# First pair's residual accumulated in PSUM by TensorE, with dummy matmuls tied to other signals

**Profiler page.** The page is one execution under the profiler, slowest core; times in us unless marked ns, Lnnn a source line. Parts: engine busy times, 40 slices in busy tenths (PEclk is TensorE's granted clock), DMA queues, the critical chain, the costliest instruction groups (busy, mean ns, idle before and its releaser), DMA issues.

```text
span 251.6 us, 4315 instructions
## 1 busy us (share of the span) xinstructions
PE 237.5 (94%) x1392; PEld 200.7 (80%) x1395; DVE 139.3 (55%) x359; ACT 132.2 (53%) x246; POOL 151.6 (60%) x141
## 2 busy tenths in 40 slices
PE   5567999999999999999999999999999999999993
PEld 2424999997888878889878888898888888888883
DVE  4699875993479647973885482332324242424233
ACT  2786659544894578558736623353535343434411
POOL 5137852258866794687586224386868686768620
PEclk9887799999999999999999999999999999999998
DMA  6851661000605233060505100004142323500002
GB/s 199 250 159 45 174 177 50 3 3 3 171 17 133 78 81 109 15 188 15 168 16 145 44 3 0 0 0 126 67 118 74 99 89 79 189 5 0 3 0 85
DMA packets 38414, 19.97 MB, mean 79 GB/s; under 512 B 29944, under 2 KB 38392, under 8 KB 38392
## 3 DMA queue, kind: packets, MB, share of 16 engines
q1 hardware_dynamic: 37544, 19.27, 26.7%
q10 hardware_dynamic: 848, 0.43, 0.6%
HBM read 18.65 MB, written 1.05 MB: 78 GB/s over the span
## 4 chain that ended last, share of the span: by engine, by line
PE 74%; DVE 10%; issue 6%; POOL 3%; ACT 3%; DMA 1%; DVEq 0%; POOLq 0%; ACTq 0%
PE bank L793 45%; PE bank L833 23%; POOL t_lo L427 2%; PE bank L814 1%; PE bank L710 1%; DVE t_sb L1239 1%; DVE t_sb L1233 1%; DMA x_sb<-in_x_dram 1%; DVE bank L1058 1%; DVE state L1034 1%; DVE stats L990 1%; PE bank L731 1%; PE bank L734 1%; POOL wlo L396 1%; DVE inv L1076 1%
## 5 line engine op out<-in xcount | busy, mean ns | idle before, releaser
L427 POOL TENSOR_TENSOR t_lo<-t_sb,t_hi 128x512 fp32r<-128x512 f32 (+1 forms) x53 | 61.9, 1168 | 70.1 <-ACT t_hi L615 66.6
L793 PE MATMUL bank<-h_hi,whi 128*128 128x512 f32 (+1 forms) x216 | 85.1, 394 | 0.3
L396 POOL TENSOR_TENSOR wlo<-raw,whi 128x768 fp32r<-128x768 f32 x42 | 77.3, 1843 | 8.4 <-ACT whi L579 7.9
L793 PE MATMUL bank<-h_hi,wlo 128*128 128x512 f32 (+1 forms) x216 | 80.4, 372 | 0.0
L793 PE MATMUL bank<-h_lo,whi 128*128 128x512 f32 (+1 forms) x216 | 80.2, 371 | 0.0
L615 ACT ACTIVATE t_hi<-t_sb 128x512 fp32r<-128x512 f32 (+1 forms) x54 | 31.5, 584 | 81.7 <-DVE t_sb L1239 81.6
L1233 DVE TENSOR_TENSOR t_sb<-bank,s_sb 128x512 f32<-128x512 f32 (+1 forms) x54 | 34.0, 629 | 70.8 <-ACT s_sb L608 36.1
L833 PE MATMUL bank<-whi,t_hi 128*128 128x256 f32 x192 | 49.7, 290 | 0.1
L833 PE MATMUL bank<-wlo,t_hi 128*128 128x256 f32 x192 | 48.1, 282 | 0.0
L793 PEld LDWEIGHTS bank<-h_hi,wlo 128*128 128x128 f32 x216 | 41.2, 191 | 7.6
L793 PEld LDWEIGHTS bank<-h_hi,whi 128*128 128x128 f32 x216 | 41.7, 193 | 5.7 <-DVE t_sb L1239 0.4
(11 more groups left out here) (122 smaller groups left out, 184.0 us busy)
## 6 DMA issues: line engine op xcount, KB each, us to landing
raw<-in_L_ffn_w_gate_dram SPq DMA_DIRECT2D x14, 384.0 KB
raw<-in_L_ffn_w_up_dram SPq DMA_DIRECT2D x14, 384.0 KB
raw<-in_L_ffn_w_down_dram SPq DMA_DIRECT2D x42, 128.0 KB
out_dram<-x SPq DMA_DIRECT2D x4, 256.0 KB, 2.6
x_sb<-in_x_dram SPq DMA_DIRECT2D x1, 512.0 KB, 6.5
ctx_tile<-in_ctx_dram SPq DMA_DIRECT2D x4, 128.0 KB, 6.0
x_sb<-in_x_dram SPq DMA_DIRECT2D x1, 256.0 KB, 3.3
ctx_sb<-in_ctx_dram SPq DMA_DIRECT2D x1, 256.0 KB, 3.9
```

Source lines behind the costliest of these rows:

```text
L396: pool.tensor_tensor(split_view(wlo, slot, part), raw_parts(slot, part), split_view(whi, slot, part).bitcast(F32), ALU.subtract).then_inc( ...
L427: pool.tensor_tensor(t_lo[k % 2][:, c], t_sb[:, c], t_hi[k % 2][:, c].bitcast(F32), ALU.subtract).then_inc(t_lo_ready, 1)
L793: last = nc.tensor.matmul(ps[:, c], up_weight(w, slot, part, k, j), h[:, k, tokens], start=(i == 0), stop=(i == len(terms) - 1))
```

**Old kernel.**

| what | value |
|---|---|
| time, median of 3 runs | 253.32 us |
| the profiled execution | 253.34 us, span 251.6 us |
| PE (TensorE) busy | 237.5 us, 94% of the span |
| DVE (VectorE) busy | 139.3 us, 55% |
| ACT (ScalarE) busy | 132.2 us, 53% |
| POOL (GpSimd) busy | 151.6 us, 60% |
| mean granted TensorE clock | 0.977 of full speed |

**Reference program.**

```python
def reference(x, ctx, w, u, gate_w, w_gate, w_up, w_down):
    # mixing: k = layernorm(x), v = ctx; a decayed softmax-like average over the sequence
    x = x + wkv(w, u, layernorm(x), ctx)
    # experts on h = layernorm(x)
    h = layernorm(x)
    probs = softmax(h @ gate_w); weight, sel = top_k(probs, 8); weight /= sum(weight)
    # every expert takes at most 2 * T * 8 / 32 tokens, in order
    for e in experts:
        y_e = (silu(h_e @ w_gate[e]) * (h_e @ w_up[e])) @ w_down[e]
    return x + sum over chosen e of weight_e * y_e
```

**Modification.** A second constant, minus the identity (`neg_ident`), is built by GpSimd. For the first pair alone, TensorE writes x into PSUM bank 4 through a matmul with the identity (`begin_residual`, between the transposes of the two pairs), and later accumulates the four blocks of `mixed` times minus the identity onto it (`end_residual`, in place of the four transposes). VectorE's two additions for this pair are gone; its statistics read PSUM, ScalarE's normalisation reads PSUM, and ScalarE copies the sum into `x1` in SBUF behind the variance's signal (`keep_x1`). The numbers of dummies and the signals that they stand behind change: 4, 5, 3, 6, 3, 3, 2 in place of 1, 4, 6, 2, 2, 2.

```diff
@@ -99,6 +99,7 @@
 
 
         ident = sb("ident", [P, P])
+        neg_ident = sb("neg_ident", [P, P])
         ident_bf = sb("ident_bf", [P, P], BF16)
         ones_bf = sb("ones_bf", [P, P], BF16)
         earlier = sb("earlier", [P, P], BF16)
@@ -180,6 +181,8 @@
         def u_ps(k):
             return ring[(2 * k + 1) % 3]
 
+
+        first_x1_ps = bank[4][:].rearrange("p (t c) -> p t c", c=C)
 
         k_ps = [bank[2], bank[5], bank[5]]
         mixed_ps = k_ps
@@ -229,6 +232,7 @@
         h_normed, h_turned, h_hi_ready, h_lo_ready = sem("h_normed"), sem("h_turned"), sem("h_hi_ready"), sem("h_lo_ready")
         logits_ready, max_ready, expd_ready = sem("logits_ready"), sem("max_ready"), sem("expd_ready")
         mask_ready, ranks_ready, parts_ready, parts_turned, route_ready = sem("mask_ready"), sem("ranks_ready"), sem("parts_ready"), sem("parts_turned"), sem("route_ready")
+        x1_kept = sem("x1_kept")
         last_weighed, wide_ready, widened = sem("last_weighed"), sem("wide_ready"), sem("widened")
         h_hi_kept, h_lo_kept, counted = sem("h_hi_kept"), sem("h_lo_kept"), sem("counted")
         w_hi_ready, w_lo_ready = sem("w_hi_ready"), sem("w_lo_ready")
@@ -373,6 +377,7 @@
 
             pool.memset(ident[:], 0.0)
             pool.memset(ident_bf[:], 0.0)
+            pool.memset(neg_ident[:], 0.0)
             pool.memset(expert3[:], 0.0)
             pool.memset(zeros_bf[:], 0.0)
             pool.memset(ones_bf[:], 1.0)
@@ -383,6 +388,8 @@
                                pattern=[[-1, P]], channel_multiplier=1)
             pool.affine_select(out=earlier[:], in_=earlier[:], compare_op=ALU.is_gt, fill=0.0, base=0,
                                pattern=[[1, P]], channel_multiplier=-1)
+            pool.affine_select(out=neg_ident[:], in_=neg_ident[:], compare_op=ALU.not_equal, fill=-1.0, base=0,
+                               pattern=[[-1, P]], channel_multiplier=1)
             for part in range(3):
                 chain.link(pool.affine_select(out=expert3[:], in_=expert3[:], compare_op=ALU.not_equal, fill=1.0,
                                               base=-part * E, pattern=[[-1, E]], channel_multiplier=1))
@@ -517,7 +524,15 @@
                 norm_apply(u, x_sb, k_normed, u.first_norm)
 
             def norm_h(u):
-                norm_apply(u, x1, h_normed, u.second_norm)
+                norm_apply(u, first_x1_ps if u is first else x1, h_normed, u.second_norm)
+
+            def keep_x1():
+
+                act.wait_ge(var_ready, first.second_norm + 1)
+                for t in range(NT):
+                    last = nc.scalar.activation(x1[:, t, :].rearrange("p (c k) -> p c k", k=KT),
+                                                first_x1_ps[:, t, :].rearrange("p (k c) -> p c k", k=KT), ACT.Copy)
+                last.then_inc(x1_kept, 1)
 
             def begin_invert(u):
 
@@ -592,6 +607,7 @@
             for part in range(3):
                 split_high(0, part, 0)
             decay_factors(1, factors[1])
+            keep_x1()
             norm_h(first)
             begin_invert(second)
             take_h(first)
@@ -686,6 +702,21 @@
                             last = nc.tensor.transpose(to[:, at:at + P], rows[:, k, :], ident[:])
                     last.then_inc(turned, 1)
 
+            def begin_residual():
+                pe.wait_ge(x_landed[0], 32)
+                nc.tensor.matmul(first_x1_ps.rearrange("p t (k c) -> p t k c", k=KT), ident[:],
+                                 x_sb[:, 0:NT, :].rearrange("p t (c k) -> p t k c", k=KT), start=True, stop=False)
+
+            def end_residual():
+
+                pe.wait_ge(consts_ready, 2)
+                pe.wait_ge(mixed_ready, 1)
+                for t in range(NT):
+                    for k in range(KT):
+                        last = nc.tensor.matmul(first_x1_ps[:, t, k * P:(k + 1) * P], mixed[0][:, (k * NT + t) * P:(k * NT + t + 1) * P],
+                                                neg_ident[:], start=False, stop=(t == NT - 1 and k == KT - 1))
+                last.then_inc(mixed_turned, 1)
+
             def turn_mixed(u):
 
                 pe.wait_ge(mixed_ready, u.n + 1)
@@ -704,7 +735,8 @@
                     if isinstance(u.n, int) and u.n == 2:
                         pe.wait_ge(counted, 1)
                 for t in range(u.tiles):
-                    rows = normed[u.norm_slot(u.second_norm)][:, t, :].rearrange("p (c k) -> p k c", k=KT)
+                    rows = normed[u.norm_slot(u.second_norm)][:, t, :]
+                    rows = rows.rearrange("p (k c) -> p k c", k=KT) if u is first else rows.rearrange("p (c k) -> p k c", k=KT)
                     for k in range(KT):
                         at = (k * u.tiles + t) * P
                         last = nc.tensor.transpose(h_ps[u.slot][:, at:at + P], rows[:, k, :], ident[:])
@@ -904,17 +936,20 @@
             pe.sem_inc(down_done, 2)
             pe.wait_ge(consts_ready, 1)
             keep_clock(10)
-            for u in first_units:
-                turn_kv(u)
-            keep_clock(1)
+            turn_kv(first)
+            begin_residual()
+            turn_kv(second)
+            keep_clock(4)
             pe.wait_ge(inv_ready, 1)
-            keep_clock(4)
-            turn_mixed(first)
+            keep_clock(5)
+            pe.wait_ge(keys_ready, 2)
+            keep_clock(3)
+            end_residual()
             keep_clock(6)
             pe.wait_ge(var_ready, first.second_norm + 1)
-            keep_clock(2)
+            keep_clock(3)
             pe.wait_ge(rstd_ready, first.second_norm + 1)
-            keep_clock(2)
+            keep_clock(3)
             turn_h(first)
             keep_clock(2)
             logits(first_routed)
@@ -1119,7 +1154,9 @@
                 link_settled(last)
 
             def stats_h(u):
-                norm_stats(x1, u)
+                if u is first:
+                    dve.wait_ge(mixed_turned, 1)
+                norm_stats(first_x1_ps if u is first else x1, u)
 
             def h_low(u):
                 dve.wait_ge(h_hi_ready, u.n + 1)
@@ -1213,7 +1250,6 @@
             end_refine(first)
             mix(first)
             weighed = begin_sums(second)
-            add_mixed(first)
             stats_h(first)
             denominators(second)
             numerators(second, weighed)
@@ -1259,6 +1295,7 @@
                     dve.wait_ge(down_done, FIRST_STEPS + 2)
                 else:
                     dve.wait_ge(y_ready, 1)
+                    dve.wait_ge(x1_kept, 1)
                 add_output(0, q)
 
             third = later(2)
```

**Predicted.** TensorE is busy almost without a gap from about 30 us, so the start of the expert products sets the time. Gains of 0.65 + 0.5 = 1.15 us gave 252.2 us, range 251.4 to 253.2.

**After the run.** Run time stayed within half a per cent, down by 0.25%.

| | before | after |
|---|---|---|
| median time | 253.44 us (22 executions) | 252.84 us (22 executions) |
| ratio, 95% interval | | 0.9975 [0.9968, 0.9983] |
| span of the profiled execution | 251.6 us | 251.3 us |
| PE busy | 237.5 us | 238.8 us |
| DVE busy | 139.3 us | 138.6 us |

The kernel is 0.6 us faster: 253.44 x (1 - 0.9975) = 0.63, with the interval 0.43 to 0.81 us. That is a gain of about 0.25% (0.17% to 0.32%).

What follows compares the result with a forecast made beforehand.

Steps and rivals of the forecast that it cites:

- the likeliest class: Whole kernel: faster by over 0.3%, chance 0.58; within 0.3% had 0.32, slower 0.10.
- first step: TensorE, busy almost without a gap from about 30 us: the change gains what it moves the expert products' start by.
- VectorE's sums for the second pair: VectorE in the head: these sums, ending at 23.68 us and holding up h's low part, move forward by about 0.65 us.
- The clock holds, half of the logits' 1.01 us is saved: TensorE around the 22nd microsecond: clock stays up, somewhat more likely than not, saving 0.5 us of the low-part logits.
- The four matmuls with minus the identity should cost what the four transposes cost, 0.66 us: TensorE, first pair's residual: accumulating mixed by matmuls takes as long as the transposes it replaces, 0.66 us.
- GpSimd passes on only part of it: Head, before the norm: the deviation stands behind GpSimd's split of weights (ends 18.88 us), so the norm starts 0.55 us earlier.
- ScalarE's two copies: ScalarE in the head: its two copies fit beside GpSimd's work; no size given.
- The feared slower way: TensorE ahead of the residual: twelve dummies at half clock hold it up by about 1.5 us, giving 254.3 us.

**Why the prediction was right in its direction and about twice too large.**

The prediction was 252.2 us in a range of 251.4 to 253.2, the likeliest class a gain above 0.3%. Measured were 252.84 us: inside the range, faster, but by 0.25%, so the class that it held likeliest was missed. It expected 1.15 us and 0.63 us came. Its first step, that the change gains what it moves the start of the expert products by, was right: from their first VectorE step to the end of the span it is 222.1 to 222.2 us in seven of eight profiled executions. Of the 0.52 us that it was too large by, 0.27 lie in one mis-sized term, VectorE's sums for the second pair (0.38 us in place of 0.65). Most of the rest, 0.24 us, is lost between the profiled executions, where the way through the head is 0.87 us shorter, and the medians, and stays open.

**The main cause of the gain is TensorE's clock.** With VectorE's additions left as they were, the changed numbers of dummies and five dummies in place of the first residual matmul, the kernel took 252.91 us against 253.58 before on the same chip, ratio 0.9975 [0.9961, 0.999], the same ratio as the whole change. The residual in PSUM alone, with the old dummies, took 253.56 us, ratio 0.9993 [0.9974, 1.0012]. The median granted clock goes with it: 0.980 before; 0.986 with the sum alone, and 0.986 with the new dummies alone and nothing in the gap between the two pairs' transposes; 0.997 with the whole change, 0.9985 with dummies and filled gap. By these clocks both were needed, work in the gap and more of it later; the change's first residual matmul (1.06 us) filled the gap by the way. The times of the two halves don't settle that by themselves: the interval of the new dummies with an empty gap is 0.9971 to 1.0004 (253.46 us), and both intervals hold the whole change's 0.9975.

**"The clock holds, half of the logits' 1.01 us is saved": right, and nearly to size.** From the start of the low part of h to VectorE's sum of the logits the profiled executions show 2.02 us before and 1.46 after, 0.56 us less, for the 0.5 that was forecast. The low-part logits themselves gave 0.39 of it (1.01 to 0.62 us, not quite half); nearly all the rest is that they no longer start late behind TensorE's earlier work at half clock (0.73 in place of 0.89 us after VectorE begins the low part). The faster transposes of h (1.12 to 0.66 us) brought nothing more: the low part of h waits for VectorE, not for them. The Trainium skill, "TensorE: Matmul & The Clock Gate", "Part 1: The HAM clock gate", says that the point at which the clock rises varies from run to run of one kernel. The traces here, one for each kernel, can't show that for the rise; they show falls near 9.0, 10.5, 21.4 and 25.2 us in four different kernels, and the 22 executions of the changed kernel had clocks from 0.985 to 1.000, which is why the clocks above are medians and not single executions.

**"VectorE's sums for the second pair move forward by about 0.65 us": this term failed, it is 0.38 us.** The path was right: in the kernel after, the chain of waits runs from the variance through VectorE's scans of the second pair to the low part of h. What was mis-sized is the price of TensorE's accumulation. "The four matmuls with minus the identity should cost what the four transposes cost, 0.66 us": they took 1.13 us, as eight records of the trace in place of four, and VectorE waited 0.50 us for them. From `mixed` to the statistics went from 2.32 to 2.00 us instead of to about 1.6. With half of those matmuls left out it was 1.55 us, and the kernel took 252.45 us, ratio 0.9957 [0.9942, 0.9972], against 0.9975 with all four. The Trainium skill, "TensorE: Matmul & The Clock Gate", "Terms", gives transpose mode as 4 times faster for float32; the traces agree in the direction only, with 1.13 / 0.66 = 1.7 times for four blocks of 128 x 128, and the measured factor is the one to go by here.

**"GpSimd passes on only part of it": not in these executions.** Its split of weights was to hold up the reciprocal deviation. But GpSimd sat idle 1.29 us before the deviation after the change, 0.61 before it; in none of the profiled executions did the deviation wait for the split alone. ScalarE's two copies fitted beside GpSimd's work, as forecast (19.76 to 20.42 us, against 19.80 to 20.77). The 0.55 us that this step gave for the norm was 0.32 (4.82 to 4.50 us from `mixed` to the norm), for the reason above.

**The feared slower way did not come.** It was that the twelve dummies ahead of the residual would run at half clock and hold it up by 1.5 us. They ran at full clock, and TensorE was idle 0.68 us before the residual. With the new dummies alone they did begin at half clock and took 3.31 us; even there TensorE was idle 0.50 us before the transposes of `mixed`.

**What stays open.** From the start of `mixed` to the first VectorE step of the expert products the profiled executions give 0.87 us for the whole change (0.38 for the sum, 0.56 for the clock, less 0.07 behind the choice of experts) and 0.54 us for clock and dummies without the sum, so the sum should show as 0.33 us. The medians don't show it: the ratio is 0.9975 with it, 0.9975 and 0.9979 without. The intervals (0.9968 to 0.9983 with; 0.9961 to 0.999 and 0.9969 to 0.9989 without) don't exclude it either, so what the sum is worth in the time isn't shown.

Two things on record could eat it. One is a later start: `mixed` began at 15.90 to 16.59 us in the four profiled executions with the sum and at 15.56 to 15.87 in the four without, after a context that landed 6.2 to 6.8 us after its issue, against 5.7 to 6.3. One execution of each kernel can't tell chance from an effect of the change, and no cause was found; with minus the identity built and left unused the context landed at 5.7 us, so that constant alone isn't it. The other was seen in one execution only: VectorE's small `neg_mean` behind the statistics, when it comes earlier, can fall into GpSimd's split of weights, which began at 16.4 to 18.2 us in the profiled executions, mostly with the landing of the weights and not with the head, and it then cost 0.91 us. In a second execution with the sum `neg_mean` (19.08 us) missed the split's end (19.07 us) by 0.01 us. How often it is hit wasn't measured.

**What to carry to other kernels.**

Before a vector operation is moved to TensorE as an accumulation, take the price from float32 matmuls of that shape in the trace and not from transposes of that shape; here the difference, 0.47 us, was more than half of what the move was to save. When a change carries both new arithmetic and new filler, run the filler alone: here dummies in a two-microsecond gap and around the norm were worth the whole measured gain. And count the clock over many executions, since the place at which it falls moves between them.

**What was not expected of the hardware.**

A VectorE instruction of 128 x 2 elements took 1.08 us in place of 0.17 while GpSimd ran a subtraction of 128 x 768 with both inputs in SBUF, and ended 0.03 us after it. The Trainium skill, "SBUF — State Buffer", "SBUF: two separate sides", says that GpSimd and a VectorE operation that needs the port pair they share (in a mode that uses both ports, or with two inputs in SBUF) hold it as an exclusive lock, and that the later of the two is fully blocked. The one execution that shows it agrees in the blocking, 1.08 us until the split's end; in which mode `neg_mean` ran, no run here shows. Two other small VectorE operations (the aggregation of the statistics, 0.25 us for two) ran at their usual length within the same GpSimd instruction.

The clock falls though TensorE is far from idle: in the kernel before it fell in the 22nd microsecond after two microseconds at 0.52 and 0.56 busy, and in the kernel after it held there at 0.78 and 0.78. But the busy share just before does not tell it. With half of the residual's matmuls left out it held through a microsecond without a single matmul:

```profile
18.00:19.00 1.00, 0.99 (x5) 1.00 0.29 87
19.00:20.00 1.00, 0.00 (x0) 1.00 0.27 97
20.00:21.00 1.00, 0.82 (x3) 1.00 0.27 95
```
